# A four-layer transformer on one core: the copy of queries and keys in memory laid out anew, three fills moved, the last layer's rows scattered

## The diff under test

In the causal attentions:

- `split` gets another layout: per pair 8 rows `e`, and inside each of them the part (high or low), two rows `p` and 1024 tokens. It is written in two halves of 64 partitions, by a new event `X`, eight DMAs of 256 KB a batch instead of four of 512 KB. `X` of the first batch's first half stands ahead of the first `L`; its second half at step 0; both halves of a later batch at step 9 of the second iteration of the batch before.
- The loads of queries have 8 as the outermost dimension, with the two copies inside, and there are two loads of keys per pair (one a copy) of 16 rows instead of one of two copies. A stack's semaphore counts 160 instead of 128.
- `L` waits for the batch's writes by count and no longer issues them.
- The three fills run in the norm's block, as its `clear` on POOL.
- `G` on ACT waits for the writes of the batch before (`s_sp`) and no longer for its stacks.

In the last stage:

- Rows in the slot buffer have 132 elements: 128 features, the token's number, three zeros. The buffer is initialised from a table that gives every free row a number of its own past the tokens (4096 and up).
- At the end of a slot, DVE converts the slot's token numbers into `place`, and POOL scatters each half slot of `y` to these rows of a buffer in token order. The slot's store by SP goes, and the 32 gathers go. `y` has four buffers instead of two.
- SP loads slot `n + 4` when slot `n` is transposed and its numbers are converted.
- After the last scatters, SP loads the rows of a batch with one DMA, four in all.

```diff
 ffn3
-        xs = nc.dram_tensor("f3_slots_in", [USED * SLOT, P], F32, kind="Internal").ap()
-        ys = nc.dram_tensor("f3_slots_out", [USED * SLOT, P], F32, kind="Internal").ap()
+        xs = nc.dram_tensor("f3_slots_in", [USED * SLOT, WIDE], F32, kind="Internal").ap()
+        ys = nc.dram_tensor("f3_rows_out", [TOK + USED * SLOT, P], F32, kind="Internal").ap()
...
-            sp.dma_start(xs.rearrange("(p a) f -> p (a f)", p=P), d["L3_zeros"].broadcast_to((P, USED * SLOT))).then_inc(s_z, 16)
+            sp.dma_start(xs.rearrange("(p a) f -> p (a f)", p=P), d["L3_free"]).then_inc(s_z, 16)
...
                     if n + RING < USED:
                         sp.wait_ge(s_tr, n + 1)
+                        sp.wait_ge(s_id, n + 1)
                         fetch(n + RING)
-                    sp.wait_ge(s_y, n + 1)
-                    sp.dma_start(ys[n * SLOT:(n + 1) * SLOT].rearrange("(a p) f -> p a f", p=P), y[:, n % 2]
-                                 ).then_inc(s_ys[n % 2], 16)
+                for k in range(OUT):
+                    sp.wait_ge(s_ys[k], 16 * HALVES * len(range(k, USED, OUT)))
+                for b in range(BATCH):
+                    sp.dma_start(back[:, b * TILES:(b + 1) * TILES, :],
+                                 ys[b * SEQ:(b + 1) * SEQ].rearrange("(i p) f -> p i f", p=P)).then_inc(s_gt[b], 16)
...
-                pool.wait_ge(s_rt, NCH)
-                for k in range(2):
-                    pool.wait_ge(s_ys[k], 16 * ((USED + 1 - k) // 2))
-                for i in range(NT):
-                    pool.indirect_dma_start(back[:, i, :], None, ys,
-                                            bass.IndirectOffsetOnAxis(ap=slot[:, i:i + 1], axis=0)
-                                            ).then_inc(s_gt[i // TILES], 16)
+                for n in range(USED):
+                    pool.wait_ge(s_y, n + 1)
+                    for a in range(HALVES):
+                        pool.indirect_dma_start(ys, bass.IndirectOffsetOnAxis(ap=place[:, n % OUT, a:a + 1], axis=0),
+                                                y[:, n % OUT, a, :], None).then_inc(s_ys[n % OUT], 16)
...
                 dve.wait_ge(s_in, LOADED)
+                done(dve.tensor_copy(rows[:, :, P], tokens))
+                done(dve.memset(rows[:, :, P + 1:], 0.0))
...
-                    if n >= 2:
-                        dve.wait_ge(s_ys[n % 2], 16 * (n // 2))
-                    dve.tensor_tensor(y[:, n % 2], y_ps[n % 2],
+                    if n >= OUT:
+                        dve.wait_ge(s_ys[n % OUT], 16 * HALVES * (n // OUT))
+                    dve.tensor_copy(place[:, n % OUT], xr[:, n % RING, :, P]).then_inc(s_id, 1)
+                    dve.wait_ge(s_id, n + 1)
+                    dve.tensor_tensor(y[:, n % OUT], y_ps[n % 2],
 causal_attention, the list of events
-    events.append(("L", 0))
+    events += [("X", 0, 0), ("L", 0)]
...
+            if it == 0 and s == 0:
+                events.append(("X", 0, 1))
...
+            if it >= 0 and g == 1 and b + 1 < BATCH and s == 9:
+                events += [("X", b + 1, 0), ("X", b + 1, 1)]
...
-        split = nc.dram_tensor(f"{name}_split", [2, 2, 2 * GROUPS, 2, 2 * HD, SEQ], F32, kind="Internal").ap()
+        split = nc.dram_tensor(f"{name}_split", [2, 2, 2 * GROUPS, HD, 2, 2, SEQ], F32, kind="Internal").ap()
...
+        def clear(pool):
+            pool.memset(ks[:].bitcast(F32), 1.0).then_inc(s_ones, 1)
+            pool.memset(qs[:].bitcast(F32), 0.0).then_inc(s_ones, 1)
+            pool.memset(vst[:], 1.0).then_inc(s_cst, 1)
+
+        norm_transpose(nc, t, sem, name, layer, SHIFT_A, SCALE_A, load, clear)
...
+                    if e[0] == "X":
+                        _, b, half = e
+                        pairs, parts = slice(half * GROUPS, (half + 1) * GROUPS), slice(half * P // 2, (half + 1) * P // 2)
+                        sp.wait_ge(s_lo, 4 * (b + 1))
+                        for r in range(2):
+                            for k, part in enumerate((high, low)):
+                                sp.dma_start(split[b % 2, r, pairs, :, k].rearrange("a e p f -> (a e) p f"),
+                                             part[parts, r].bitcast(F32)).then_inc(s_sp, 16)
...
-                        if g == 0:
-                            sp.wait_ge(s_lo, 4 * (b + 1))
-                            for r in range(2):
-                                for k, part in enumerate((high, low)):
-                                    sp.dma_start(split[b % 2, r, :, k], part[:, r].bitcast(F32)).then_inc(s_sp, 16)
-                            sp.wait_ge(s_sp, 64 * (b + 1))
+                        sp.wait_ge(s_sp, 64 if it < 2 else 128 * (b + 1))
...
-                                             q[part].rearrange("(e p) f -> e (p f)", p=2).unsqueeze(0)
-                                             .broadcast_to((2, HD, 2 * SEQ))).then_inc(s_ld[it % STACKS], 16)
-                            sp.dma_start(ks[row:row + 4 * HD, it % STACKS].bitcast(F32),
-                                         k.rearrange("k (e p) f -> (k e) (p f)", p=2).unsqueeze(0)
-                                         .broadcast_to((2, 2 * HD, 2 * SEQ))).then_inc(s_ld[it % STACKS], 16)
+                                             q[:, part].rearrange("e p f -> e (p f)").unsqueeze(1)
+                                             .broadcast_to((HD, 2, 2 * SEQ))).then_inc(s_ld[it % STACKS], 16)
+                            for copy in range(2):
+                                sp.dma_start(ks[row + 2 * copy * HD:row + 2 * (copy + 1) * HD, it % STACKS].bitcast(F32),
+                                             k.rearrange("e k p f -> (e k) (p f)")).then_inc(s_ld[it % STACKS], 16)
...
-                pool.memset(ks[:].bitcast(F32), 1.0).then_inc(s_ones, 1)
-                pool.memset(qs[:].bitcast(F32), 0.0).then_inc(s_ones, 1)
-                pool.memset(vst[:], 1.0).then_inc(s_cst, 1)
...
-                            for it in range(b * GROUPS - STACKS, b * GROUPS):
-                                act.wait_ge(s_ld[it % STACKS], 128 * (it // STACKS + 1))
+                            act.wait_ge(s_sp, 128 * b)
```

38 lines of the change are left out of this document (21 added, 17 removed).

## The program it belongs to

```python
h = _layernorm(x) * (1 + ca) + sa
x = x + ga * attention_l(h)        # l = 0, 1, 2, 3
h = _layernorm(x) * (1 + cb) + sb
x = x + gb * ffn_l(h)
```

```python
q, k = rope(q, pos), rope(k, pos)
score = einsum('bqd,bkd->bqk', q, k)
score = where(causal[None], score, -inf)
attn = softmax(score / sqrt(8), axis=-1)
out = einsum('bqk,bkd->bqd', attn, v)
```

```python
logits = xf @ gate_w.T + gate_b
top1 = argmax(logits, axis=-1)
for e in range(8):
    h = relu(xf @ w1[e].T + b1[e])
    y = h @ w2[e].T + b2[e]
    out = out + where((top1 == e)[:, None], y, 0)
```

## The kernel as it stood

| | |
|---|---|
| median of 3 runs | 5098.07 us (5085.99 to 5104.14) |
| the profiled execution's own time | 5113.55 us |
| its span, first to last instruction | 5111.8 us |
| PE busy | 4230.1 us (83%) |
| DVE busy | 3134.4 us (61%) |
| ACT busy | 2383.1 us (47%) |
| POOL busy | 784.3 us (15%) |
| mean granted TensorE clock | 0.880 |
| moved by DMA | 103.30 MB, mean 20 GB/s |
| first causal attention, about | 2343 to 3073 us of the span |
| second causal attention, about | 3413 to 4179 us |
| last stage, about | 4870 us to the end |

### Its profile

One profiled execution on the slowest core, in us unless ns is written; L12 is line 12 of the kernel. 1 busy time (PEld: TensorE's weight loads), 2 busy tenths in 40 slices (PEclk: granted clock), 3 DMA queues, 4 the chain that ended last, 5 costly groups with the idle time before them and its releaser, 6 DMA issues. The chain is left out here.

```text
span 5111.8 us, 67589 instructions
## 1 busy us (share of the span) xinstructions
PE 4230.1 (83%) x21763; PEld 2228.2 (44%) x21763; DVE 3134.4 (61%) x6680; ACT 2383.1 (47%) x4327; POOL 784.3 (15%) x795
## 2 busy tenths in 40 slices
PE   6999999999999998794788896975788875995146
PEld 4555555555555554442333333332333334442035
DVE  5666566656666665444777666754676767227943
ACT  4555555555555554342455563522566551442012
POOL 0000000000000000232111212311222110330222
PEclk9999999999999999797788897986888887997558
DMA  1000000000000000000011100001110100000022
GB/s 41 5 6 5 5 5 5 7 3 7 5 5 5 6 5 11 9 8 30 35 50 45 44 19 14 8 15 43 44 43 28 46 20 1 11 7 4 0 85 75
DMA packets 68975, 103.30 MB, mean 20 GB/s; under 512 B 12736, under 2 KB 52288, under 8 KB 63808
## 3 DMA queue, kind: packets, MB, share of 16 engines
q1 hardware_dynamic: 66752, 96.92, 5.7%
q0 software_dynamic: 2048, 4.20, 0.3%
HBM read 75.01 MB, written 27.00 MB: 20 GB/s over the span
## 5 line engine op out<-in xcount | busy, mean ns | idle before, releaser
L1987 ACT ACTIVATE a_p<-PS 128x512 f32<-128x512 f32 (+3 forms) x1536 | 670.8, 491 | 475.7 <-PE PS L1878 467.5
L2325 ACT ACTIVATE a_p<-PS,a_nmax 128x1024 f32<-128x1024 f32 x520 | 580.0, 1115 | 478.9 <-DVE a_nmax L2382 465.4
L2382 DVE TENSOR_REDUCE a_nmax<-PS 128x1 f32<-128x1024 f32 x520 | 636.9, 1225 | 252.8 <-PE PS L2239 250.1
L2062 DVE TENSOR_REDUCE a_nmax<-PS 128x2 f32<-128x1024 f32 (+3 forms) x640 | 571.9, 902 | 324.9 <-PE PS L1888 319.1
L2265 PEld LDWEIGHTS PS<-ident,a_p 128*128 128x128 f32 x4096 | 451.5, 141 | 312.4 <-issue 241.3
L2265 PE MATMUL PS<-ident,a_p 128*128 128x128 f32 x4096 | 550.6, 277 | 12.5 <-issue 11.8
L2252 PE MATMUL PS<-a_blk,a_vst 128*64 128x512 f32 x2048 | 545.3, 616 | 0.0
L1878 PE MATMUL PS<-a_qs,a_ks 64*128 64x512 f32 (+3 forms) x1536 | 437.9, 484 | 121.7 <-DMA a_qs<-a_nmaxt 80.7
L2422 DVE COPY a_blk<-PS 128x512 f32<-128x512 f32 x512 | 352.0, 687 | 188.6 <-PE PS L2265 186.6
L1888 PE MATMUL PS<-a_ks,a_qs 64*128 64x512 f32 (+3 forms) x1536 | 357.8, 415 | 110.9 <-DMA a_qs<-a_qs 86.8
L1915 PE MATMUL PS<-a_p,a_vst 128*32 128x256 f32 (+2 forms) x4608 | 417.8, 438 | 13.9 <-ACT a_at L1995 12.2
(11 more groups left out here) (356 smaller groups left out, 5756.3 us busy)
## 6 DMA issues: line engine op xcount, KB each, us to landing
a_qs<-a_split SPq DMA_DIRECT2D x128, 128.0 KB
a_ks<-a_split SPq DMA_DIRECT2D x64, 256.0 KB
a_wqk<-in_L_qk SPq DMA_DIRECT2D x33, 256.0 KB, 2.6
a_split<-a_high SPq DMA_DIRECT2D x16, 512.0 KB
a_split<-a_low SPq DMA_DIRECT2D x16, 512.0 KB
f_w<-in_L_w SPq DMA_DIRECT2D x32, 128.0 KB, 2.1
a_qs<-a_nmaxt SPq DMA_DIRECT2D x256, 4.0 KB
f_sel_f<-in_gate_rows SPq DMA_DIRECT2D x3, 1024.0 KB, 4.8
```

The costliest lines, as they stand in the source:

```text
L1987: act.activation(probs[:, x % RING, j, 0:WIDTH[s]], filled(("T", it, s, j))[:, 0:WIDTH[s]], ACT.Exp, scale=scale).then_inc(s_tf, 1)
L2062: last = dve.tensor_reduce(nm[:, it % 2, place, 2 * p:2 * p + 2, i % 4], ps[:, :, 0:rest], AX, ALU.max, negate=True)
L2325: act.activation(probs[c][:, j, i, :], score_ps[n % 2], ACT.Exp, bias=nmax[:, NS * c + n:NS * c + n + 1], accum_out=sums[:, c, n:n + 1]).t ...
L2382: dve.tensor_reduce(nmax[:, NS * c + n:NS * c + n + 1], score_ps[n % 2], AX, ALU.max, negate=True).then_inc(s_mx, 1)
```

## A guess before measuring

PE was taken as the busiest engine, so gains come from its waits and the program's end. Terms sum to 192.2 us: 5113.55 becomes 4921.4 profiled, less 15.5 gives 4906 us, range 4872 to 4948.

## Timing with the edit

New time over old: 0.9623, so faster.

The changed kernel takes 4911.02 us in the median (4896.50 to 4915.53, 4 runs), the kernel before on the same chip 5100.45 (5085.99 to 5104.14): a ratio of 0.9623, 95% interval 0.9608 to 0.9638, 189 us less. The forecast was 4906, in a range of 4872 to 4948. In a second comparison, for which the same kernel was run again, the ratio was 0.9607 (0.9582 to 0.9632).

What follows compares the result with a forecast made beforehand.

Steps and rivals of the forecast that it cites:

- fills into the norm: Causal attentions: POOL's three memsets move into the norm, saving 13.1 us twice, 26.2 us.
- first stacks: Start of each causal attention: PE starts 15.5 us after the low parts, not 38.5, saving 23 us twice, 46 us.
- boundary waits: Batch boundaries of the causal attentions: all six PE waits for placed maxima go, 79 us; bounds 64 and 79.
- clock: Behind the boundary waits: PE's low granted clock of 0.50 shortens, saving 15 us; bounds 0 and 25.
- last stage: End of the program: scatters inside the slot loop replace 32 gathers after it, saving 26 us; bounds 22 and 29.
- the cover is the norm: Fills: POOL has no work in the norm, 32 us for 13.1 us of memsets, so they are hidden there.
- the port: Rival in the norm: POOL's memsets and DVE's small operations hold each other up, 3 us a norm, 4912 us; chance 0.25.
- 16 engines keep 25 GB/s each: First stacks: transfers spread over 16 DMA engines at 25 GB/s each, with landing 8.5 us for the loads instead of 23.7.
- the layout does not spread: Rival at the stack loads: they still run on two engines, first stacks gain 32 us less, 4938 us; chance 0.07.
- slots late: Rival in the last stage's slot loop: loads take 4.5 us, 19 of 23 slots wait 1 us, 4926 us; chance 0.10.
- the slow side of 4935: Time from the gains' lower bounds: 10 us less at first stacks, 15 of clock, 4 at the end.
- One sign of being wrong: The forecast is wrong if PE's clock stays low without the waits; one of three such signs, no size given.

Runs made afterwards that it cites:

- the fills kernel: The changed kernel with POOL's three fills back at the start of the attention's own block; 4915.23 us, ratio 0.9651 to the kernel before.
- the second profile: The changed kernel run again without a change, as base for later kernels on the same chip; 4904.09 us, ratio 0.9607 to the kernel before.
- extra products on PE: The kernel before with 24 extra PE products (16 at one boundary) ahead of the six boundary waits; 5112.94 us, ratio 1.0020.
- going back: The changed kernel with the last stage of before (store by slots, 32 gathers at the end); 4926.35 us, ratio 0.9648.
- the kernel with four edits: The changed kernel with the norm's constant as tensor and third fill moved, earlier high-part writes, eight issues a stack, ACT's copies moved; 4868.55 us, 0.9532.
- three kernels: The changed kernel with loads over two engines (4968.26 us), with late writes (4913.72 us), and with both (5038.94 us).

## Looking back

### Why the prediction was right, and where its steps were off

The time came out 5 us from the forecast, and all named signs but two came. The terms, for both attentions together:

| term | forecast | measured | from |
|---|---|---|---|
| fills into the norm | 26.2 | 16.5 | 8.9 and 7.6, the fills kernel and the changed one |
| first stacks | 46 | 38 | 38.5 less 19.7 us after the low parts, 38.6 less 19.1; 34.5 in the second profile |
| boundary waits | 79 | 79 | no such wait left |
| clock | 15 | about 30 | extra products on PE: 29, interval 21 to 37 |
| last stage | 26 | 28 | 50.0 less 22.0, and 27.7 by going back |

- *Fills.* The step that failed is "the cover is the norm"; the rival *the port* was the right reading, with 4 us a norm instead of 3; the other 1.4 us, the fill of `latent` in the second attention, no rival had. I had it begin at DVE's first normalisations; it began earlier. At 2350.60 DVE's addition of a constant to 128x8 elements met POOL's second fill, and both ended together, after 5.30 and 5.22 us: a small operation was held for a whole fill, and a second one until the third fill ended at 2358.6. DVE's addition into `X`, whose other operand is in PSUM, ran beside the first fill in 0.69 us as before. That is the rule of the Trainium skill (SBUF — State Buffer, "Who interferes with whom"): tensor_scalar can take the port pair that DVE shares with POOL, for the whole instruction, and an operation with at most one SBUF input outside these modes doesn't contend with POOL. The trace agrees with both halves, and the kernel with four edits, where the constant is added as a second tensor beside POOL's fills, took 0.17 us again.
- *First stacks.* The writes took the 7 us of the forecast, 2405.51 - 2398.51. The loads took 12.7 us instead of 8.5, though they are only ten issues, 6.3 us, where the forecast counted twelve. The failed step is that 16 engines keep 25 GB/s each: in the windows they were 0.55 busy at 111 GB/s, 12.6 GB/s for a busy engine, half the rate of the writes and loads of the earlier trace rows. The last row there could have warned me: 290 GB/s at a share of 1.20 are 15 GB/s for a busy engine. In the kernel with four edits it rose again, to 17; the reason was not settled. Spreading did what the rival *the layout does not spread* denied, but not eightfold.
- *Boundaries.* Right in sum and in mechanism: the chain had 24 us of room, and the change goes far below it. What the forecast did not say, and three kernels showed, is that the early writes or the wider loads alone would have been enough.
- *Clock.* The mechanism was right, the size was not. I took 15 with an upper bound of 25, since some stretches "have other causes"; but those with other causes are others. Of the six behind the waits nearly all of the low clock goes when PE doesn't stand still, about 30 us. Against the profile of before, 54 and 51 us of the attentions' 188 and 181 us in the two profiles of the changed kernel are not explained by the other terms, but that profile is 13 us above its median; by the medians of the two comparisons 28 and 40 us are left, near the 29 (21 to 37).
- *Last stage.* Right. The scatters cost nothing in the loop, whose period is 3.74 us (`y` at 4796.56 and 4800.30; 3.73 before): the load of the last slot is issued at 4860.0 and lands 2.2 us later, PE wants it at 4863.3, so the rival *slots late* missed by 1.1 us. The rows of 528 B land in 2.2 us, as 512 B did; the extra beats that the Trainium skill (DMA: Bandwidth & Descriptors, "How a descriptor splits into AXI transactions") counts for a descriptor that does not start on a 256 B address can't be seen in that.

The errors had both signs: 18 us too much for the fills and stacks, some 15 too little for the clock and 2 for the end. That is why the sum held so well, and it was partly luck. The range was narrower than its own terms allowed: the slow side of 4935 leaves out two of the forecast's bounds, 15 us at the boundaries and 26.2 at the fills, and with them it would have been 4976. The two signs that did not come are the first scores 15 us after the low parts (19.7) and a DMA share near 1 during the writes (0.64, 0.84). One sign of being wrong came in part: behind the waits for ACT in the second attention the clock is at 0.50, as it was before.

### What to carry to other kernels

A wait on the tensor engine costs its own length and then the low clock behind it; here waits of 3.5 to 4.7 us had about the same low stretch behind them as waits of 15, so to shorten a wait gave little until it was gone. Where a chain has slack, price each part of a change against the slack alone before adding them up: two parts that each free the boundary are worth no more there than one. And work that is moved under another engine's cover must be looked at instruction by instruction: the cover was 32 us long and idle, and still 4 us were lost at an operation of 8 elements. And what the moved work had itself covered, here a fill by another engine, is then waited for.

### What the runs showed of the hardware that I had not expected

- The granted clock fell to 0.50 behind standing stretches of 3.5 to 4.7 us even where PE had worked without a gap for 10.6 us just before, and behind waits of 2.9 us for ACT; behind one of 1.18 us it did not. Stretches of 10 us at 0.50 also stand where PE had no wait over 1.2 us, as at 2946 us in the changed kernel, so not all of the low clock hangs on waits.
- Two fills of POOL one behind the other held DVE's operation for 5.30 us: it did not get in between them. It began at 2350.60, 0.11 us before the first one's record ended (2345.49 + 5.22), and ended with the second.
- Six loads, two of them into 32 partitions, brought a stack to PE in 8.2 and 8.8 us; eight loads into 16 partitions each took 12.1 to 14.5, in alternating order 13.6 and 13.8.
- A float32 product of 128x512 is two records in the profile; their number is not the number of products.
